# Attention and scan kernel: part of the second scan's sums moved from VectorE into PSUM, with a reordered tail

### Which function is being tuned?

```python
x = x + conv_attention(group_norm(x))     # 8 heads, 3x3 windows
x = x + scan4(group_norm(x))

def s6_scan(x, A, Bv, Cv, Dv, res):       # x: [N, L, C]
    h = h @ A + Bv * x_t                  # for t = 0 .. L-1
    y_t = Cv * h + (Dv + res) * x_t

def scan4(x):                             # columns, rows, and two diagonals
    return y_h + y_v + diag_map + anti_map
```

### What does the change do?

The six `rest` pieces of chunks 1 to 4 leave the list of the second scan. In their place TensorE opens two PSUM banks with a product of zeros (396 columns each), ScalarE copies steps 0 to 2 of the chunks' state into them (`seed_rests`), TensorE adds the three products of each pair of chunks on top (`rest_products`), and ScalarE copies the sums back to `state` (`rest_copy`). What reads these chunks waits for the copies. In the tail the first image's first half is transposed before the last three pieces of the scan, GpSimd finishes both halves of the first image before it turns to the second, the tiles of the second half get their own part ahead of those of the first half, and the stores change places accordingly.

```diff
...
     pairs(4, 8, inside[1], inside[2])
     end(3, 2, "pairs0")
     end(2, 1, "pairs0")
-    rest(1, 3, 1, "pairs0")
-    rest(1, 3, 2, "pairs0")
     end(5, 2, "end3", "pairs4")
     end(4, 1, "end3")
-    rest(1, 3, 3, "pairs0")
-    rest(3, 5, 1, "end2")
     end(6, 1, "end5")
     end(7, 2, "end5")
-    rest(3, 5, 2, "end2")
-    rest(3, 5, 3, "end2")
     for power in range(1, length):
         rest(5, 8, power, "end6")
     assert (chunks, groups) == (8, [(0, 2), (2, 5), (5, 8)])
     return pieces
 
 
-def pieces_through(pieces, chunk):
-
-    return max(n for n, p in enumerate(pieces) if p[1].start <= chunk < p[1].stop) + 1
+def pieces_over(pieces, c0, c1):
+
+    return max(n for n, p in enumerate(pieces) if p[1].start < c1 and c0 < p[1].stop) + 1
+
+
+def piece_of(pieces, to, step):
+
+    return max(n for n, p in enumerate(pieces) if p[1] == to and p[2].stop == step + 1) + 1
 
 
 def conv_attention_scan(nc, ins, out, shape, heads, depth, groups):
...
         lines_added = [sem("lines_added0"), sem("lines_added1")]
         last_lines, y_ready = sem("last_lines"), sem("y_ready")
         out_done, out_copied = sem("out_done"), [sem("out_copied0"), sem("out_copied1")]
-        tiles_done, tiles_copied = sem("tiles_done"), [sem("tiles_copied0"), sem("tiles_copied1")]
+        tiles_done, tiles_copied = [sem("tiles_done0"), sem("tiles_done1")], [sem("tiles_copied0"), sem("tiles_copied1")]
         stored = sem("stored")
         power_done, power_made = sem("power_done"), sem("power_made")
+        rests_opened, rests_seeded, rests_done, rests_made = (sem(n) for n in ("rests_opened", "rests_seeded", "rests_done", "rests_made"))
 
         job_done, act_drained, dve_drained = sem("job_done"), sem("act_drained"), sem("dve_drained")
         parity_made = sem("parity_made")
...
         SCAN_GROUPS = [(0, 2), (2, 5), (5, 8)]
         PIECES = [scan_pieces(CHUNKS, CHUNK, [(0, 4), (4, 8)]), paired_pieces(CHUNKS, CHUNK, SCAN_GROUPS)]
 
+        RESTS = [(1, 3), (3, 5)]
+        REST_BANKS = [op_ps, scan_ps]
+        REST_NEEDS = [slice(1, 4, 2), slice(2, 3)]
+
         SCAN_FROM = SLOTS - 4
         SCAN_AT = [(SCAN_FROM, 4)] + [(SLOTS - 3, k) for k in range(1, 4)] + [(SLOTS - 2, k) for k in range(4)] + [(LAST, 2)]
         TAIL_PIECES = range(len(SCAN_AT), len(PIECES[0]))
         NORM2_SLOT = STRIPS + 2
 
+
+        def rest_bank(n):
+            c0, c1 = RESTS[n]
+            return REST_BANKS[n][0:C, 0:(c1 - c0) * (CHUNK - 1) * NSEQ].rearrange("c (a j n) -> c a j n", j=CHUNK - 1, n=NSEQ)
+
+        def rest_state(n):
+            return state[:, 1, slice(*RESTS[n]), 0:CHUNK - 1, :]
 
         def pieces_at(s, k):
             return [SCAN_AT.index((s, k))] if (s, k) in SCAN_AT else []
...
                 sp.dma_start(y_v[0][:, half], by_token[:, 0, half]).then_inc(stored, 16)
 
             store(0)
+            store(1)
             sp.wait_ge(tiles_copied[0], 1)
             sp.dma_start(*tiles_to_store(0)).then_inc(stored, 16)
-            store(1)
             sp.wait_ge(stored, 16 * 4)
 
 
...
 
                 return OUT_BANKS[1][2 * t // TILES][:, C * (t % (TILES // 2)):C * (t % (TILES // 2) + 1)]
 
+            def open_rests(n):
+
+                if n == 0:
+                    pe.wait_ge(averaged2, 1)
+                else:
+                    pe.wait_ge(scan_add[0], len(PIECES[0]))
+                c0, c1 = RESTS[n]
+                width = (c1 - c0) * (CHUNK - 1) * NSEQ
+                nc.tensor.matmul(REST_BANKS[n][0:C, 0:width], blank[:, 0:C], blank[:, 0:1].broadcast_to([P, width]), start=True, stop=False).then_inc(rests_opened, 1)
+
+            def rest_products(n):
+
+                c0, c1 = RESTS[n]
+                pe.wait_ge(scan_add[1], piece_of(PIECES[1], REST_NEEDS[n], CHUNK - 1))
+                pe.wait_ge(rests_seeded, n + 1)
+                for j in range(CHUNK - 1):
+                    done = nc.tensor.matmul(rest_bank(n)[:, :, j, :], powers[:, POWER[j + 1], :], state[:, 1, c0 - 1:c1 - 1, CHUNK - 1, :],
+                                            start=False, stop=j == CHUNK - 2)
+                done.then_inc(rests_done, 1)
+
             def open_tiles(u):
+                pe.wait_ge(rests_made, u + 1)
                 nc.tensor.matmul(tile(TILES // 2 * u), blank[:, :], blank[:, 0:C], start=True, stop=False)
 
             def out_own(u):
...
                     pe.wait_ge(last_lines, 2)
                 for t in range(TILES // 2 * u, TILES // 2 * (u + 1)):
                     done = nc.tensor.matmul(tile(t), own[:, 1, P * t:P * t + P], ident[0:C, 0:C], start=False, stop=t == TILES // 2 * (u + 1) - 1, is_transpose=True)
-                done.then_inc(tiles_done, 1)
+                done.then_inc(tiles_done[u], 1)
 
             def out_rows(u):
 
                 pe.wait_ge(scan_add[1], len(PIECES[1]))
+                pe.wait_ge(rests_made, len(RESTS))
                 for h in range(H // 2 * u, H // 2 * (u + 1)):
                     part = slice(W * (h % CHUNK), W * (h % CHUNK) + W)
                     nc.tensor.matmul(tile(h // CHUNK)[part], rows(1, 0, W)[:, :, h], c_diag[:, :], start=False, stop=False)
...
             scan_product(0, next(rest))
             keep_busy(1, job_ps)
             pe.wait_ge(dr_made, 1)
-            for p in range(len(PIECES[1])):
+            ends = next(p for p, piece in enumerate(PIECES[1]) if len(range(CHUNKS)[piece[1]]) == 2 and piece[1].step)
+            scan_product(1, 0)
+            open_rests(0)
+            open_rests(1)
+            for p in range(1, ends + 4):
                 scan_product(1, p)
-            pe.wait_ge(averaged2, 1)
+            rest_products(0)
+            for p in range(ends + 4, ends + 6):
+                scan_product(1, p)
+            rest_products(1)
+            for p in range(ends + 6, ends + 8):
+                scan_product(1, p)
+            out_transposes(0)
+            for p in range(ends + 8, len(PIECES[1])):
+                scan_product(1, p)
             open_tiles(0)
-            pe.wait_ge(scan_add[0], len(PIECES[0]))
             open_tiles(1)
             out_rows(0)
+            out_rows(1)
+            out_transposes(1)
+            out_own(1)
             out_own(0)
-            out_transposes(0)
-            out_rows(1)
-            out_own(1)
-            out_transposes(1)
 
 
         @block.scalar
...
 
             def weigh_down(i, c0, c1):
 
-                act.wait_ge(scan_add[i], pieces_through(PIECES[i], c1 - 1))
+                act.wait_ge(scan_add[i], pieces_over(PIECES[i], c0, c1))
                 after(act, down_pool[0], i * len(DOWN_CHUNKS[0]))
                 dst = weighed[:, 0, chunk_rows(c0, c1)].rearrange("c (h w) -> c h w", w=W)
                 nc.scalar.activation(dst, down(i, c0, c1), ACT.Copy, scale=cvec).then_inc(down_weighed[i], 1)
 
             def weigh_along(c0, c1):
 
-                act.wait_ge(scan_add[0], pieces_through(PIECES[0], c1 - 1))
+                act.wait_ge(scan_add[0], pieces_over(PIECES[0], c0, c1))
                 dst = weighed[:, 1, :].rearrange("c (h w) -> c w h", w=W)[:, CHUNK * c0:CHUNK * c1, :]
                 nc.scalar.activation(dst, rows(0, CHUNK * c0, CHUNK * c1), ACT.Copy, scale=cvec).then_inc(along_weighed, 1)
 
             def weigh_lines(i, c0, c1):
 
-                act.wait_ge(scan_add[i], pieces_through(PIECES[i], c1 - 1))
+                act.wait_ge(scan_add[i], pieces_over(PIECES[i], c0, c1))
                 part = slice(CHUNK * c0, CHUNK * c1)
                 nc.scalar.activation(weighed_lines[:, i, :, part], diagonals(i)[:, :, part], ACT.Copy, scale=cvec).then_inc(line_terms[i], 1)
 
...
                 n = NJ // 2 * C
                 nc.scalar.activation(by_token[:, 0, u * n:u * n + n], OUT_BANKS[0][u][:, 0:n], ACT.Copy).then_inc(out_copied[u], 1)
 
+            def seed_rests(n):
+
+                c0, c1 = RESTS[n]
+                act.wait_ge(rests_opened, n + 1)
+                act.wait_ge(scan_add[1], max(piece_of(PIECES[1], slice(*group), j) for group in SCAN_GROUPS if group[0] < c1 and c0 < group[1] for j in range(1, CHUNK - 1)))
+                nc.scalar.activation(rest_bank(n), rest_state(n), ACT.Copy).then_inc(rests_seeded, 1)
+
+            def rest_copy(n):
+
+                act.wait_ge(rests_done, n + 1)
+                nc.scalar.activation(rest_state(n), rest_bank(n), ACT.Copy).then_inc(rests_made, 1)
+
             def tiles_copy():
-                act.wait_ge(tiles_done, 2)
+                act.wait_ge(tiles_done[1], 1)
                 n = TILES // 2 * C
                 nc.scalar.activation(by_token[:, 1, n:2 * n], OUT_BANKS[1][1][:, 0:n], ACT.Copy).then_inc(tiles_copied[1], 1)
                 act.wait_ge(tiles_copied[1], 1)
...
             weigh_lines(0, 0, CHUNKS)
             own_part(1)
             weigh_along(*DOWN_CHUNKS[0][1])
+            for n in range(len(RESTS)):
+                seed_rests(n)
             own_lines()
+            for n in range(len(RESTS)):
```

(9 more changed lines are left out.)

### What did one profiled run look like?

The page is one execution under the profiler, slowest core; times in us unless marked ns, Lnnn a source line. Parts: engine busy times, 40 slices in busy tenths (PEclk is TensorE's granted clock), DMA queues, the critical chain, the costliest instruction groups (busy, mean ns, idle before and its releaser), DMA issues.

```text
span 109.8 us, 4027 instructions; the slowest of 8 cores (109.0 to 109.8 us)
## 1 busy us (share of the span) xinstructions
PE 101.6 (93%) x1633; PEld 82.7 (75%) x1633; DVE 72.1 (66%) x187; ACT 62.5 (57%) x128; POOL 43.2 (39%) x57
## 2 busy tenths in 40 slices
PE   6998999999999979999999999899988999799870
PEld 6997776778788868877887878485957788469750
DVE  0444854546779688775846759787646778789960
ACT  5051569659654734778486668837353473982230
POOL 8932075923030538312213067530323045473820
PEclk9999999999999999999999999999999999999999
DMA  2740501522520035000341143211200000000035
GB/s 69 170 107 0 154 0 37 152 63 67 148 73 6 0 77 142 2 6 0 92 126 40 28 113 112 62 46 52 86 12 0 9 3 0 0 3 0 6 119 167
DMA packets 11042, 6.45 MB, mean 59 GB/s; under 512 B 2372, under 2 KB 10791, under 8 KB 11024
## 3 DMA queue, kind: packets, MB, share of 16 engines
q1 hardware_dynamic: 10064, 5.71, 18.8%
q10 hardware_dynamic: 960, 0.49, 1.8%
HBM read 1.36 MB, written 0.79 MB: 20 GB/s over the span
## 4 chain that ended last, share of the span: by engine, by line
PE 80%; ACT 7%; DVE 5%; issue 3%; POOL 2%; POOLq 0%; DVEq 0%; ACTq 0%
PE v_ps L528 10%; PE op_ps L552 8%; PE qt_ps L515 8%; PE score_ps L505 7%; PE pt_ps L539 6%; PE op_ps L576 5%; PE job_ps L598 5%; PE scan_ps L654 5%; PE pt_ps L709 4%; ACT state L885 3%; PE qt_ps L562 3%; PE score_ps L654 3%; PE scan_ps L598 2%; PE qt_ps L654 2%; PE v_ps L654 1%
## 5 line engine op out<-in xcount | busy, mean ns | idle before, releaser
L1248 POOL TENSOR_TENSOR probs<-probs,mx 128x480 f32<-128x480 f32 (+1 forms) x17 | 16.0, 943 | 47.2 <-DVE mx L1017 47.2
L1004 DVE TENSOR_TENSOR probs<-score_ps,fixed_in 128x480 f32<-128x480 f32 (+1 forms) x17 | 10.6, 623 | 8.0 <-PE score_ps L505 8.0
L840 ACT ACTIVATE v_tok<-v_ps 120x512 f32<-120x512 f32 (+1 forms) x12 | 7.2, 597 | 9.7 <-PE v_ps L528 8.5
L528 PE MATMUL v_ps<-weights,xw 99*120 99x256 f32 (+1 forms) x48 | 12.6, 385 | 0.0
L831 ACT ACTIVATE q_sb<-qt_ps 128x256 f32<-128x256 f32 x16 | 6.1, 383 | 9.9 <-PE qt_ps L515 9.7
L515 PE MATMUL qt_ps<-xp,weights 99*128 99x128 f32 x64 | 11.0, 294 | 0.0
L1017 DVE TENSOR_REDUCE mx<-probs 128x8 f32<-128x480 f32 (+1 forms) x17 | 10.6, 623 | 0.5
L826 ACT ACTIVATE probs<-probs 128x480 f32<-128x480 f32 (+1 forms) x17 | 9.8, 575 | 1.8 <-POOL probs L1248 1.8
L505 PE MATMUL score_ps<-k_bd,q_sb 64*32 64x120 f32 x512 | 10.4, 270 | 0.1
L552 PE MATMUL op_ps<-v_sb,pt_sb 128*32 128x66 f32 x480 | 10.1, 223 | 0.2 <-DVE x L1037 0.2
L552 PEld LDWEIGHTS op_ps<-v_sb,pt_sb 128*32 128x32 f32 x480 | 7.7, 108 | 3.4 <-issue 3.3
(11 more groups left out here) (150 smaller groups left out, 205.1 us busy)
## 6 DMA issues: line engine op xcount, KB each, us to landing
v_sb<-v_tok SPq DMA_DIRECT2D x24, 123.8 KB, 2.6
v_sb<-v_tok SPq DMA_DIRECT2D x8, 82.5 KB
out<-by_token SPq DMA_DIRECT2D x3, 192.0 KB, 2.5
by_token<-in_x SPq DMA_DIRECT2D x1, 384.0 KB, 3.2
v_sb<-v_tok SPq DMA_DIRECT2D x8, 41.2 KB
weights<-in_weights SPq DMA_DIRECT2D x1, 198.0 KB
by_token<-in_x ACTq DMA_DIRECT2D x1, 192.0 KB, 2.8
by_token<-in_x SPq DMA_DIRECT2D x1, 192.0 KB, 2.9
```

The costliest lines, as they stand in the source:

```text
L528: done = nc.tensor.matmul(dst, xw[:, g % 2, 2 * pair + t, 0:KC * (r1 - r0)], wv.rearrange("c (j e d) -> c e j d", e=2, d=depth), start=Tru ...
L1004: nc.vector.tensor_tensor(by_bank(probs[:, s % 2, heads_of(g), 0:NK], g), scores_of(g), by_bank(mask[:, heads_of(g)], g), ALU.add)\
L1248: nc.gpsimd.tensor_tensor(scores, scores, mx[:, s % 2, heads_of(g)].unsqueeze(2).broadcast_to(list(scores.shape)), ALU.subtract)\
```

### What were the times without the change?

| what | value |
|---|---|
| median of 3 runs | 117.74 us (112.27 to 118.4) |
| the profiled execution's own time | 111.62 us |
| its span, slowest core | 109.8 us (cores 109.0 to 109.8) |
| TensorE busy | 101.6 us, 93% |
| VectorE busy | 72.1 us, 66% |
| ScalarE busy | 62.5 us, 57% |
| GpSimd busy | 43.2 us, 39% |
| chain that ended last | PE 80%, ACT 7%, DVE 5%, issue 3%, POOL 2% |

### Did it help?

The kernel now needs 0.7% more time.

The changed kernel is slower: over 20 runs each, the ratio to the kernel before is 1.007, with a 95% interval of 1.0046 to 1.0094. That is about +0.8 us on 111.6 us. The medians beside it (112.55 us after, 117.73 us before) say nothing of the change, since about half of the runs of before were executions with a lower clock on some cores, and the ratio leaves those out.

The account below looks back on a forecast made before the run. The prediction took TensorE to set the end of the second image's scan and the tail. Its costs and savings, +0.6 - 0.9 = -0.3 us, gave 117.4 us against 117.74, with a range of 111.3 to 118.4 us.

Parts of the forecast that it names:

- landing of the last store: End of the kernel: an earlier first store thins the queue of stores, saving another 0.2 us.
- openings delay the scan by TensorE's work: Second scan: two opening products, 1.3 us together, start the second product about 0.7 us late; half is swallowed, leaving +0.3 us.
- four transposes inside the scan: Second scan: four transposes of the first image move from the tail ahead of the last three products, +0.3 us.
- sums moved from VectorE to PSUM: Second scan: six additions leave VectorE, but TensorE keeps all their products; no saving was counted for it.
- shorter tail: Tail: transposes moved out, a 0.25 us wait for GpSimd gone, the second diagonal freed of GpSimd beside it; together about -0.7 us.
- The bound: Second image's scan and the tail behind it: TensorE sets the end, busy 4.20 of 4.20 us from 98.4 to 102.6 us.
- The openings' own price: Between the second scan's first and second product: two products of 396 columns, an estimated 0.66 us each, together 1.3 us.
- The step that failed: Second scan: later products wait for inputs and VectorE anyway, swallowing about half of the 0.7 us delay, leaving +0.3 us.
- such a collision in the tail: Tail: VectorE's second diagonal took 1322 ns of 1.51 us for two while GpSimd ran y_cm; the change frees it.
- way to slower: Openings delay the scan by 1.3 us, the short-row last store lands later: some 119 us; slower by over 2% had chance 0.07.

### Why was the prediction wrong?

The forecast was -0.3 us in sum and a time within 2%; measured was a ratio of 1.007 (1.0046 to 1.0094), +0.8 us. "Within 2%" held, the direction did not. (The forecast of 117.4 us was given with a range of 111.3 to 118.4 us; the measured median of 112.55 us lies in it, but so would almost any result, as the range is as wide as the spread of the kernel before.) **The main cause: the two opening products of zeros delay VectorE's second gain operation (96x1, `scalar_tensor_tensor`) until GpSimd's addition of own and weighed is running, and it is then held until that addition ends: 954 ns instead of 146 ns.** It stands in VectorE's queue ahead of the third addition, so the whole scan waits. With only the gain operations moved ahead by one piece, everything else as changed, the scan fell from 11.57 to 10.83 us and the ratio to 0.9982 (0.9953 to 1.0011). With only the openings added to the kernel before, the operation took 0.95 us there too, and the scan rose from 10.25 to 11.33 us. A second step was off by almost as much: the landing of the last store was to become 0.2 us shorter and became 0.47 us longer.

Point by point, in us. The end of the kernel is cut into the second image's scan, the tail (to the end of the last copy to the tokens) and the landing (from there to the end of the span), each the median over 8 cores. The scan took 10.25 us before and 11.57 us after; 10.83 us with only the gain operations of the changed kernel moved ahead; 10.48 us with one of the two openings of the changed kernel put in the place of filler products ahead of the scan; and 10.58 us with only the new order of the tail in the kernel before.

| step | forecast | measured | from |
|---|---|---|---|
| openings delay the scan by TensorE's work | +0.3 | +0.35 | 10.83 - 10.48 |
| four transposes inside the scan | +0.3 | +0.33 | 10.58 - 10.25 |
| gain operation held by GpSimd | none | +0.74 | 11.57 - 10.83 |
| sums moved from VectorE to PSUM | 0 | -0.10 | 10.48 - 10.58 |
| shorter tail | -0.7 | -0.98 | 3.35 - 4.33 |
| landing of the last store | -0.2 | +0.47 | 3.50 - 3.03 |
| sum | -0.3 | +0.81 | |

- **The bound was right.** The prediction said that TensorE sets the end of the scan and keeps all its products. It is full there in both kernels (4.20 of 4.20 us, then 4.47 of 4.50), and six additions taken from VectorE buy only 0.10 us.
- **The openings' own price was right**: 0.67 us each, 0.35 us of them felt. The second product came 0.76 us late (95.39 against 93.78 for the first, where it was 94.18 against 93.33), for a forecast of about 0.7 us. **The step that failed** is the sentence that the later products "wait for inputs and for VectorE anyway, which swallows about half", and with it a price of 0.3 us for a delay that cost 1.09 us. It followed the products and not what else stood in VectorE's queue. The delay of the second addition also moved the second gain operation: it had ended 0.24 us before GpSimd's addition began, and now it began 0.33 us after that.
- The evidence was in the rows read. The prediction named such a collision in the tail, where one of two equal diagonals took 1322 ns and the other 272 ns while GpSimd ran beside them. It priced its removal and did not ask where the change would make a new one.
- **The tail was right and undersized**, -0.98 us for -0.7 us. With GpSimd's second y_cm out of the way the two diagonals take 0.44 us together instead of 1.51 us. The new order of the tail alone, in the kernel before, gives the same 3.35 us. Which of its parts gave more than forecast was not taken apart.
- **The landing had the wrong sign.** An early first store was to thin the queue and save 0.2 us. The other three stores are now issued closer together, within 0.66 us instead of 1.29, and the last of them has rows of 384 bytes in place of 1536, which the prediction had only in its way to slower. With the long rows put last again the landing fell from 3.50 to 3.17 us, but the three stores were then issued within 0.88 us, and the copies before them took 0.21 us longer, so that the time did not follow (ratio 1.0076, 1.0043 to 1.011). By the DMA packets in the traces the last store took as long to move in every order (0.86 to 0.90 us); 0.26 of the 0.47 us is a later first packet. How much is due to the rows and how much to the crowding stays open.
- The prediction's strongest way to slower had the openings delay the scan by their full 1.3 us. The place was right; the mechanism was not: two products of 1.33 us together delayed the scan by 1.09 us, and two thirds of that were VectorE's wait for GpSimd.

The runs show that the operation is held, and until when. The Trainium skill states a mechanism for it in "SBUF — State Buffer", section "SBUF: two separate sides": VectorE operations with two SBUF inputs and GpSimd operations that read SBUF share a port pair that is an exclusive lock; whoever starts first keeps it for its whole instruction, and "the other fully blocks". With that rule the trace agrees: the held operation ended at 97.22 us, with GpSimd's own at 97.21. So does its neighbour: the first gain operation, with one tensor input, took its usual 0.14 us at 96.21 us beside GpSimd.

### What carries over to other kernels?

Before adding work to one engine, follow the delay into the queues of the others, and look there for short operations that read two tensors from SBUF: if the delay moves one beside a long GpSimd operation, its price becomes the rest of that operation, whatever its size. Here the two gain operations, moved up by one addition, took back 0.74 us of a 0.81 us loss. Work taken off an engine that does not set the end (six additions, 0.10 us) does not pay for work put on the one that does (0.35 us). And a first store issued earlier does not by itself shorten the landing: look at how closely the last stores follow each other, and at the rows of the one that comes last.

### What did the runs show of the hardware?

- A VectorE operation on 96x1 elements took 954 ns beside a GpSimd addition of 96x512, and 146 ns away from it; on the eight cores of the changed kernel it took 949 to 974 ns. Additions with one operand in PSUM ran at their usual length beside GpSimd (0.36 us at 95.87 us, in the run with the gain operations ahead).
- A product of 396 zero columns takes TensorE 0.67 us, although it does nothing but open a bank.
- A store of 192 KB sent its first packet 1.40 us behind its issue when two others had been issued in the 0.66 us before it, and 0.98 us when it was the second of four; it is the same store in the changed kernel and in the kernel before.
- As the last store, 192 KB took 0.90 us from first to last packet in rows of 384 bytes and 0.86 to 0.88 us in rows of 1536 bytes. Earlier in the queue the short rows took 0.76 to 0.86 us (kernel before), and a store of long rows with no other under way 0.63 to 0.73 us (the first one of the changed kernel). The Trainium skill, in "DMA: Bandwidth & Descriptors", section "Specifications", asks for transfers of at least 512 bytes for the full rate; the direction of these earlier stores agrees.
